# The second layer's semantic term: all six score tiles by VectorE's addition instead of three by fp16 matmuls

**Profile.** One profiled execution on the slowest core, in us unless ns is written; L12 is line 12 of the kernel. 1 busy time (PEld: TensorE's weight loads), 2 busy tenths in 40 slices (PEclk: granted clock), 3 DMA queues, 4 the chain that ended last, 5 costly groups with the idle time before them and its releaser, 6 DMA issues.

```text
span 1898.9 us, 53980 instructions
## 1 busy us (share of the span) xinstructions
PE 1824.5 (96%) x23163; PEld 1462.0 (77%) x23163; DVE 1166.1 (61%) x2905; ACT 780.5 (41%) x1569; POOL 431.9 (23%) x520
## 2 busy tenths in 40 slices
PE   7889999999999999998998999999999999999998
PEld 4567888888888888884576788878787888888884
DVE  5776676767676767555543556566665656565653
ACT  3243454454454545443122334434343434343441
POOL 3032332423332424211000112211111112121120
PEclk9999999999999999999999999999999999999999
DMA  6652343443433433424175122323131413232221
GB/s 264 136 174 64 135 139 115 135 131 105 124 118 113 127 119 109 146 81 168 42 126 183 26 55 80 97 70 103 47 114 42 127 50 101 62 110 60 81 57 44
DMA packets 122311, 198.49 MB, mean 105 GB/s; under 512 B 40424, under 2 KB 109432, under 8 KB 115480
## 3 DMA queue, kind: packets, MB, share of 16 engines
q1 hardware_dynamic: 116600, 164.50, 30.7%
q10 hardware_dynamic: 5472, 30.54, 4.3%
HBM read 133.91 MB, written 60.88 MB: 103 GB/s over the span
## 4 chain that ended last, share of the span: by engine, by line
PE 80%; DVE 8%; DMA 5%; ACT 3%; issue 2%; POOL 2%; SPq 0%; ACTq 0%; DVEq 0%
PE proj L512 53%; PE pv L665 5%; PE proj L478 5%; PE rows L618 4%; PE st L641 4%; PE rows L512 3%; PE st L649 2%; DMA arena<-k_dram 2%; DMA k_dram<-arena 2%; PE rows L619 2%; DVE wparts L1354 1%; DMA cbuf<-w_dram 1%; DVE arena L1376 1%; POOL arena L1267 1%; PE rows L627 1%
## 5 line engine op out<-in xcount | busy, mean ns | idle before, releaser
L512 PE MATMUL proj<-w_hl,cbuf 128*128 128x128 f16 x9600 | 603.2, 219 | 0.7 <-issue 0.7
L512 PE MATMUL proj<-cbuf,w_hl 128*128 128x322 f16 (+1 forms) x3840 | 591.5, 300 | 2.2 <-issue 2.2
L512 PEld LDWEIGHTS proj<-w_hl,cbuf 128*128 128x128 f16 x9600 | 553.4, 98 | 12.5 <-issue 1.3
L512 PEld LDWEIGHTS proj<-cbuf,w_hl 128*128 128x128 f16 x3840 | 367.5, 97 | 166.0 <-issue 3.0
L1267 POOL TENSOR_TENSOR arena<-arena 128x400 f16<-128x400 f32 x240 | 235.2, 980 | 932.1 <-ACT arena L1015 932.1
L1014 ACT ACTIVATE arena<-st,rs 128x400 f16<-128x400 f32 x480 | 287.3, 599 | 323.0 <-PE st L649 128.8
L990 ACT ACTIVATE arena<-proj 128x323 f16<-128x323 f32 (+1 forms) x160 | 70.6, 442 | 542.2 <-PE proj L512 530.8
L1015 ACT ACTIVATE arena<-st,rs 128x400 f32<-128x400 f32 x480 | 286.0, 596 | 0.0
L1562 DVE TENSOR_TENSOR arena<-arena 128x400 f16<-128x400 f32 x240 | 144.6, 602 | 146.6 <-ACT arena L1015 143.3
L665 PEld LDWEIGHTS pv<-arena 128*128 128x128 f16 x4480 | 183.4, 97 | 29.5 <-POOL arena L1267 8.2
L665 PE MATMUL pv<-arena 128*128 128x66 f16 (+1 forms) x4480 | 198.2, 185 | 6.9 <-POOL arena L1267 5.7
(11 more groups left out here) (166 smaller groups left out, 1792.5 us busy)
## 6 DMA issues: line engine op xcount, KB each, us to landing
arena<-k_dram SPq DMA_DIRECT2D x240, 185.2 KB, 3.6
k_dram<-arena SPq DMA_DIRECT2D x80, 322.5 KB, 2.9
c_dram<-cbuf SPq DMA_DIRECT2D x16, 1290.0 KB, 6.4
raw<-ctx_dram SPq DMA_DIRECT2D x14, 1290.0 KB, 7.8
cbuf<-c_dram SPq DMA_DIRECT2D x12, 1290.0 KB
cbuf<-w_dram ACTq DMA_DIRECT2D x24, 640.0 KB, 7.5
arena<-q_dram SPq DMA_DIRECT2D x48, 125.0 KB, 2.6
cbuf<-c_dram ACTq DMA_DIRECT2D x2, 2580.0 KB
```

Of the source, the lines that this page charges most:

```text
L512: mm = nc.tensor.matmul(out, x[a](k), w[b](k), start=(k == 0 and m == 0), stop=(k == KT - 1 and m == 2))
```

**Old kernel.**

| | before |
|---|---|
| median of 3 runs | 1900.07 us (1899.58 to 1904.18) |
| profiled execution, its own time | 1900.69 us |
| its span | 1898.9 us |
| granted TensorE clock, whole span | 0.994 |
| busy over the span: PE, DVE, ACT, POOL | 1824.5, 1166.1, 780.5, 431.9 us |
| 1120 to 1800 us, inside layer two: PE, DVE, ACT, POOL | 673.15, 414.00, 277.68, 128.61 us of 680 |
| granted clock in that stretch | 1.00 |

**Task.**

```python
scores = jnp.einsum('bhqd,bhkd->bhqk', q_h, ip_k_h) * scale
text_probs = jax.nn.softmax(jnp.einsum('bqc,bkc->bqk', q, k_text) * scale, axis=-1)
q_sem = jnp.einsum('bqk,bkc->bqc', text_probs, text)
sem = jnp.einsum('bqc,bnc->bqn', q_sem, ip) * scale
fused = scores + SEM_SCALE * sem[:, None, :, :]
ip_probs = jax.nn.softmax(fused, axis=-1)
ip_probs = ip_probs * spatial_mask[None, None, :, None]
ip_out = jnp.einsum('bhqk,bhkd->bhqd', ip_probs, ip_v_h)
```

**Change tried.** The fp16 parts, their scale, their diagonal and the matmuls with it are taken out. `sem_t` holds all six tiles: TensorE turns three more pieces of `semq` per sample (the one of tile 0 from a padded view, into the other bank), ScalarE copies them in two operations, VectorE adds the term to each of the six tiles, and every exponential of the layer waits for the addition. In VectorE's order `normalise` is split, so that its reads of `pv` come ahead of the addition to tile 0 and the rest behind it; `new_scale` of the second layer moves to the end of its window.

```diff
-ADDED = (1, 3, 5)
...
-        semq = [raw[0:S, n * IP:(n + 1) * IP] for n in range(2)]
-        ti = raw[:, 2 * IP:3 * IP]
-        sem_lo = [raw[0:S, 3 * IP + n * SW // 2:3 * IP + (n + 1) * SW // 2].bitcast(F16) for n in range(2)]
-        junk = raw[0:S, 3 * IP + SW:3 * IP + SW + (IP + 1) // 2].bitcast(BF16)[:, 0:IP]
-        sem_hi = sb("sem_hi", [S, 2, SW], F16)
-        sem_t = sb("sem_t", [P, 2, len(ADDED), S], F32)
+        semq = [raw[0:S, n * SW + IPO:n * SW + KW] for n in range(2)]
+        semq0 = [raw[0:S, n * SW:n * SW + P] for n in range(2)]
+        ti = raw[:, 2 * SW:2 * SW + IP]
+        junk = raw[0:S, 3 * SW:3 * SW + (IP + 1) // 2].bitcast(BF16)[:, 0:IP]
+        sem_t = sb("sem_t", [P, 2, NT, S], F32)
...
-        unit = sb("unit", [S, 2, S], BF16)
-        ss = sb("ss", [S, 6], F32)
...
-            return len(ADDED) * (u - STEPS)
+            return NT * (u - STEPS)
...
                 need(pe, p_high, u * NT + j - 1)
                 a, b = ip_cols(j)
-                alone = l == 0 or j in ADDED
                 for h in range(HG):
                     mm = nc.tensor.matmul(st[:, j % 2, h * S:(h + 1) * S], kp[:, u % 2, h, a:b],
-                                          qp[:, r % 2, q_col(g, h):q_col(g, h) + S], start=alone or h == 0,
-                                          stop=alone)
-                if not alone:
-                    if g == 0 and j == 0:
-                        pe.wait_ge(sem_ok, 2 * (r % B) + 2)
-                        pe.wait_ge(unit_ok, r % B + 1)
-                    for m, part in enumerate((sem_hi[:, r % 2], sem_lo[r % 2])):
-                        mm = nc.tensor.matmul(st[:, j % 2, 0:Q4].rearrange("p (h q) -> p h q", h=HG), part[:, a:b],
-                                              unit[:, r % 2].unsqueeze(1).to_broadcast([S, HG, S]),
-                                              start=False, stop=m == 1)
+                                          qp[:, r % 2, q_col(g, h):q_col(g, h) + S], start=True, stop=True)
                 mm.then_inc(s_full, 1)
...
                 pe.wait_ge(semq_ok, i + 1)
                 row_ready(pe, "semT", i)
-                for n, j in enumerate(ADDED):
+                for j in range(1, NT):
                     a = ip_cols(j)[0] - IPO
-                    mm = nc.tensor.transpose(rows[:, 0, n * S:(n + 1) * S], semq[i % 2][:, a:a + P], ident[0:S, 0:S])
+                    nc.tensor.transpose(rows[:, 0, (j - 1) * S:j * S], semq[i % 2][:, a:a + P], ident[0:S, 0:S])
+                mm = nc.tensor.transpose(rows[:, 1, 0:S], semq0[i % 2], ident[0:S, 0:S])
                 mm.then_inc(row_full, 1)
...
             def exps(u, j):
 
                 r = u // G
-                if u >= STEPS and j in ADDED:
-                    act.wait_ge(s_sum, sums(u) + ADDED.index(j) + 1)
+                if u >= STEPS:
+                    act.wait_ge(s_sum, sums(u) + j + 1)
                 else:
                     act.wait_ge(s_full, u * NT + (j + 1))
                 low_done(act, u, j - 3)
...
-            def semantic(i):
-
-                act.wait_ge(semq_ok, i + 1)
-                act.wait_ge(sem_chain, 5 * i + 5)
-                if i >= 2:
-                    act.wait_ge(s_full, NT * G * (B + i - 1))
-                nc.scalar.activation(sem_hi[:, i % 2, IPO:KW], semq[i % 2], ACT.Copy,
-                                     scale=ss[:, 4:5]).then_inc(sem_ok, 1)
-
             def turn_semantic(i):
 
                 row_filled(act, "semT", i)
                 if i >= 2:
                     act.wait_ge(s_sum, sums((B + i - 1) * G))
-                nc.scalar.activation(sem_t[:, i % 2].rearrange("p n q -> p (n q)"), rows[:, 0, 0:len(ADDED) * S],
-                                     ACT.Copy).then_inc(row_free, 1)
+                nc.scalar.activation(sem_t[:, i % 2, 1:].rearrange("p n q -> p (n q)"), rows[:, 0, 0:(NT - 1) * S],
+                                     ACT.Copy)
+                nc.scalar.activation(sem_t[:, i % 2, 0], rows[:, 1, 0:S], ACT.Copy).then_inc(row_free, 1)
...
                 exps(u, 4)
-                if l and i < B - 1 and g == 4:
-                    semantic(i + 1)
                 if more:
                     v_unit(n, 1)
...
             turn_semantic(0)
-            semantic(0)
...
-            def normalise(u):
-
-                r = u // G
+            def read_pv(u):
+
                 dve.wait_ge(pv_tile, NT * (u + 1))
                 if u:
                     row_filled(dve, "oT", u - 1)
@@ -1573,6 +1547,10 @@
                 for b in range(2):
                     nc.vector.tensor_reduce(acc[:, b], out[:, b, :, 0:2 * D].rearrange("s h (m d) -> s h d m", m=2),
                                             AX.X, ALU.add).then_inc(pv_read if b else norm, 1)
+
+            def normalise(u):
+
+                r = u // G
...
-            def semantic_scale(i):
-
-                r = B + i
-                dve.wait_ge(semq_ok, i + 1)
-                dve.wait_ge(sem_ok, 2 * i)
-                nc.vector.tensor_reduce(ss[:, 1:2], semq[i % 2], AX.X, ALU.max,
-                                        apply_absolute_value=True).then_inc(sem_chain, 1)
-                dve.wait_ge(sem_chain, 5 * i + 1)
-                scale_chain(ss, sem_chain, 5 * i, ss[:, 4:5], ss[:, 5:6])
-                dve.wait_ge(sem_chain, 5 * i + 5)
-                if i >= 2:
-                    dve.wait_ge(s_full, NT * G * (B + i - 1))
-                nc.vector.tensor_scalar(unit[:, i % 2], ident[0:S, 0:S], ss[:, 5:6], None, ALU.mult).then_inc(unit_ok, 1)
-
-            def semantic_low(i):
-
-                dve.wait_ge(sem_ok, 2 * i + 1)
-                nc.vector.scalar_tensor_tensor(sem_lo[i % 2][:, IPO:KW], semq[i % 2], ss[:, 4:5],
-                                               sem_hi[:, i % 2, IPO:KW], ALU.mult, ALU.subtract).then_inc(sem_ok, 1)
-
             def add_semantic(u, j):
 
-                if u < STEPS or j not in ADDED:
+                if u < STEPS:
                     return
                 i = u // G - B
                 dve.wait_ge(s_full, u * NT + j + 1)
-                if u % G == 0:
+                if u % G == 0 and j == 0:
                     row_done(dve, "semT", i)
                 tile = st[:, j % 2, 0:Q4].rearrange("p (h q) -> p h q", h=HG)
-                term = sem_t[:, i % 2, ADDED.index(j)].unsqueeze(1).to_broadcast([P, HG, S])
+                term = sem_t[:, i % 2, j].unsqueeze(1).to_broadcast([P, HG, S])
                 nc.vector.tensor_tensor(tile, tile, term, ALU.add).then_inc(s_sum, 1)
...
                 if u % STEPS and more:
                     k_unit(n, 1)
                 if u % STEPS:
+                    read_pv(u - 1)
+                add_semantic(u, 0)
+                if u % STEPS:
                     normalise(u - 1)
                 if l == 0 and g == 1 and i < B - 1:
                     context_scale(i + 1)
                 if l == 0 and g == 2 and i < B - 1:
-                    new_scale(r + 1)
-                if ahead and g == 0:
                     new_scale(r + 1)
                 if ahead and g == 3:
                     probs_put(i + 1)
@@ -1700,13 +1659,10 @@
                 if ahead and g == 2:
                     logits(i + 1)
                 add_semantic(u, 2)
-                add_semantic(u, 3) if 2 not in ADDED else None
+                add_semantic(u, 3)
                 prob_low(u, 2)
-                add_semantic(u, 3) if 2 in ADDED else None
...
-                if ahead and g == 4:
-                    semantic_scale(i + 1)
...
-                    if ahead and g == 4:
-                        semantic_low(i + 1)
...
+                if ahead and g == 0:
+                    new_scale(r + 1)
...
             semantic(0)
-            semantic_scale(0)
...
-            semantic_low(0)
```

More of the change, by code:

```diff
@@ L198, in xattn_pair_kernel @@
                                                                    sem("back_ok"), sem("zeroed"), sem("pads"))
-        probs, semq_ok, sem_ok, mxh_ok = sem("probs"), sem("semq_ok"), sem("sem_ok"), sem("mxh_ok")
-        sem_chain, unit_ok = sem("sem_chain"), sem("unit_ok")
+        probs, semq_ok, mxh_ok = sem("probs"), sem("semq_ok"), sem("mxh_ok")
         sem_turned, s_sum = sem("sem_turned"), sem("s_sum")
@@ L1213, in clear_arena @@
                     for n in range(2):
-                        nc.gpsimd.memset(sem_lo[n][:, 0:IPO], 0.0)
+                        nc.gpsimd.memset(semq0[n][:, 0:IPO], 0.0)
                 for b in range(2):
@@ L1750, in _ @@
             nc.vector.tensor_copy(ident16[:], ident)
-            for n in range(2):
-                nc.vector.memset(sem_hi[:, n, 0:IPO], 0.0)
             nc.vector.memset(mx[:], 0.0).then_inc(ready, 1)
@@ L1820, in _ @@
                     window(0, i, g)
+            read_pv(STEPS - 1)
             normalise(STEPS - 1)
@@ L1882, in _ @@
                     window(1, i, g)
+            read_pv(2 * STEPS - 1)
             normalise(2 * STEPS - 1)
```

**After the run.** The kernel needs nearly the same time, 0.25% less.

| | before | changed |
|---|---|---|
| median | 1900.38 us (1894.12 to 1905.57, 20 runs) | 1895.87 us (1889.83 to 1902.58, 20 runs) |
| ratio, 95% interval | | 0.9975 (0.9965 to 0.9984) |
| profiled execution, its own time; its span | 1900.69; 1898.9 us | 1890.29; 1888.5 us |
| 1120 to 1800 us: PE, DVE, ACT busy | 673.15, 414.00, 277.68 us | 652.46, 451.65, 277.22 us |

The kernel is 0.25% faster, 4.5 to 5 us, where 18 were predicted. Measured later on two chips, each time beside the kernel before on the same chip, the ratio was 0.9980 and 0.9970. This is what the changed kernel shows where the earlier trace rows stood, by line, between 1120 and 1790 us: busy time, mean ns of one, idle before it.

The account below looks back on a forecast made before the run. Layer two was taken as bound by TensorE. A gain of 2.45 us per sample, about 20 us over 8, less 4 for transposes, plus some 2 of scale work, made 18 us: 1882 us, range 1868 to 1893.

Parts of the forecast that it names:

- taking the matmuls away: Layer two, TensorE: dropping six narrow matmuls at 0.17 us each frees 1.0 us in each of 40 windows, 41 us.
- the window g = 3: Layer two, window with the text product: the product covers the tail chain, so it keeps about 0.9 us.
- the tail chain: Layer two, score tile 4 to second maximum's matmul: grows from 3.84 to 4.1 us, TensorE's own work falls to 3.07.
- The step that failed: Layer two, ordinary windows: the addition's latency makes TensorE give back about 0.6 of the 1.0 us freed.
- the window with the context fetch: Layer two: this window already waits for K to land and so gains almost nothing.
- the window that made the parts: Layer two: this window keeps about 0.8 us of the 1.0 us freed.
- the transposes: Three more fp32 transposes per sample, at most 0.258 us each: at most 6 us over 8 samples, likelier 4.
- some 2 us of scale work gone ahead of the first window: Ahead of the first window: scale work that disappears saves some 2 us.

**Why the prediction was wrong.**

The main cause of the outcome: VectorE's additions lie in the chains that TensorE waits for, and give back most of what the removed matmuls are worth. With the additions to tiles 0, 2 and 4 taken away (and the term set to zero) the kernel took 0.9830 of before, with them 0.9975: 27 of 32 us, within 5 us. By the windows of layer two it is 20 of 27 us.

A sample has five windows, g = 0 to 4; g = 1 fetches the next context, g = 2 makes the text logits, g = 3 the text product, g = 4 made the fp16 parts. Point by point:

- Forecast: taking the matmuls away frees 1.0 us per window. Right: the recorded 0.33 us is the length of one matmul, the spacing of 0.17 us is its cost, and the window g = 3, which no VectorE chain gates, fell from 25.69 to 24.69 us, where 0.9 was forecast. With the additions left out too, g = 0, 2 and 4 were also 1.02 to 1.05 us shorter than before; g = 1 was not, as TensorE then waited for K there. The Trainium skill, TensorE: Matmul & The Clock Gate, Single matmul latency, estimates (398 + N) / 2.4 ns for one bf16 matmul with 128 rows and columns at full clock, 332.5 ns at N = 400. The trace, with 100 rows, agrees with 330 to 333 ns.
- Forecast: in ordinary windows the tail chain of addition, exponentials, subtraction, V's low part and first maximum grows from 3.84 to 4.1 us and so gives back 0.6 us of the 1.0. Right in mechanism, and in size for g = 0, which fell by 0.41 us, and by 0.61 more with the additions left out. The size is partly luck. The 3.84 us were read in the one window g = 1 that a wait for K had lengthened; undisturbed it was 3.68 us before, all of it TensorE's own work (estimated at 3.4), and it is 3.96 now. Both ends were 0.15 us too high, so the growth came out: 0.28 us against 0.26. Doing the first maximum ahead of V's low part took 0.33 us off each of g = 0, 2 and 4 and brought the kernel to 0.9922.
- **The step that failed** took g = 2 for an ordinary window with 0.4 us to gain. It lost 0.94 us: the additions gave back 1.97 us there, not 0.6. In g = 2 VectorE also reduces the text logits, and this stood in front of the addition to tile 2. Before, tile 2 had its term from TensorE and ScalarE did not wait for VectorE there. Now the wait for the logits went on through the addition, ScalarE's two exponentials and its exponential of the logits, to TensorE's turn of the last output, which stood 1.06 us for the logits' PSUM bank. Moving only the addition ahead of the logits gave 0.93 us per sample back and the kernel 0.9939. The other 0.4 us of the miss stayed: the exponential of the logits still came behind the two that wait for the addition, and with the additions left out it was gone too; no run shows it by itself. In all, 1.3 us missed in each of seven samples is over 9 us. The forecast had about 16 us for the windows of layer two; they fell by 8.5, as g = 4 did better than forecast by 2.5 us in all and small waits for K took about one.
- Forecast: the window with the context fetch waits for K and gains almost nothing. Right in its number (18.71 to 18.73 us), wrong in its reason. That wait came from one window of g = 1; in the whole stretch before, TensorE's weight loads waited 0.7 us for K in 2 places, and two more profiles of before show g = 1 at 18.70 to 18.71 us in every sample. What cost g = 1 its gain was the moved scale computation: nine small VectorE operations, 1.6 us, in front of the shift's copy made TensorE's first tile 0.41 us late and K's store 1.1 us late. With them behind the first subtraction of g = 0, g = 1 fell to 18.30 us, g = 0 stayed at 18.31, and the kernel was 5 us faster than the changed one on the same chip, 3 of them seen in the windows. The prediction read past this line of the change.
- Forecast: the window that made the parts keeps 0.8, less 0.5 for the transposes. It kept 0.66: five turns take 0.62 us where three took 0.45, so one costs 0.09 us and not up to 0.26; 0.3 us per sample, 2 us in all instead of 4. The rest of the difference lies in its tail, 4.19 us before and 3.96 now, where the making of the parts stood; no run took that out by itself.
- Forecast: some 2 us of scale work gone ahead of the first window. Not seen: the stretch from layer one to the first window of layer two scatters by more.

The windows of layer two account for 8.5 us (7.7 for all but the first and the last two, some 0.4 for the first and for the last but one), and the ratios for 4 to 6. Much of the difference goes with TensorE's granted clock, which no step of the prediction had: it was 0.9919 on average over the runs of the changed kernel and 0.9936 over those of before, and a run of either kernel is 1.5 to 1.7 us longer for each 0.001 less. That is about 3 us, an estimate. Runs with the same granted clock (0.991, 0.992, 0.993) are 5.4, 7.7 and 5.3 us shorter in the changed kernel. Part of the loss lies in the start, which became some 1.8 us longer, with a granted clock of 0.63 instead of 0.76 between 137 and 151 us, where TensorE stands idle a microsecond longer. Why it does stays open, and so does a scatter of up to 5 us in layer one at full clock.

**What to carry to other kernels.**

Work moved from the busiest engine to a half idle one is priced by the chains it enters, not by the idle time of its new engine: here 41 us of matmuls (an estimate from their spacing) against 70 us of additions on an engine busy 61% of the time came to 5 us. Walk through every kind of window, not only the plain one, and ask of each new operation what its engine waits for just ahead of it in program order, and who stands behind it; one wait in front of one addition cost 7 us. The Trainium skill, Perfetto Trace Analysis, Optimization Strategy, says to look for the gaps on the most contended engine and for what ends them; doing so for each of the five windows led here to the 1.06 us in g = 2 and the 0.41 us in g = 1, which the shares of busy time hid.

A small operation put at the end of a window is not out of the way if the next window begins with something urgent on the same engine. 1.6 us of scales there cost 0.41 us on TensorE and sent a store off 1.1 us later; behind the first subtraction, where VectorE had slack, they cost nothing (18.31 against 18.30 us).

Read a tail's length in several windows before building on it: the one read here was the one g = 1 out of eight that a wait had stretched, 3.84 us against 3.68.

**What the runs showed of the hardware.**

The fp32 addition in PSUM over 400 columns took 578 ns on average, with the broadcast second operand in SBUF. The Trainium skill, VectorE: DVE Perf Modes, The TRN2 errata, gives (N + 151) / 0.96 ns for an fp32 addition of two tensors, an estimate of 574 ns at N = 400, and the trace agrees. What counts in a chain is the delay to the next engine: ScalarE started 0.60 to 0.62 us after the addition did.

The median windows of layer two repeat to 0.03 us between executions and chips, while K's way through DRAM does not: its store and its reload were issued 2.6 to 3.0 us apart in most windows of layer two, but 4.9 us in one of before (1388.86 to 1393.75). Differences of 0.3 us per window were read from the windows' lengths where the medians could not tell them apart.

TensorE's granted clock differs from run to run in one kernel, from 0.990 to 0.997 in before, and the time with it: the run at 0.997 took 1891.1 us, the four at 0.991 averaged 1900.9. So two medians a few microseconds apart are better compared at the same granted clock, or window by window.
